# Statistics of v in a fused Mamba and channel-mix kernel: taken by ScalarE with sums as a second result, in place of VectorE's bn_stats

**Trace summary.** One profiled execution on the slowest core, in us unless ns is written; L12 is line 12 of the kernel. 1 busy time (PEld: TensorE's weight loads), 2 busy tenths in 40 slices (PEclk: granted clock), 3 DMA queues, 4 the chain that ended last, 5 costly groups with the idle time before them and its releaser, 6 DMA issues.

```text
span 900.3 us, 9229 instructions
## 1 busy us (share of the span) xinstructions
PE 826.5 (92%) x2450; PEld 399.1 (44%) x2450; DVE 875.7 (97%) x928; ACT 717.4 (80%) x1222; POOL 842.6 (94%) x410
## 2 busy tenths in 40 slices
PE   8987988999999999999999999999999999978996
PEld 5433434444444534444353444535344453533443
DVE  6998899999999999999999999999999999999997
ACT  5887778878887888888888888887888788877774
POOL 2998799998999999999999999999999999999993
PEclk9998999999999999999999999999999999999999
DMA  4645444544544545555455544454544444555421
GB/s 129 220 161 181 141 146 151 186 155 164 177 163 160 174 155 192 159 175 167 152 180 174 189 165 152 147 189 163 173 164 166 153 166 160 177 157 170 159 70 36
DMA packets 55798, 144.40 MB, mean 160 GB/s; under 512 B 5146, under 2 KB 22594, under 8 KB 55746
## 3 DMA queue, kind: packets, MB, share of 16 engines
q1 hardware_dynamic: 54098, 143.78, 48.3%
q10 hardware_dynamic: 1648, 0.03, 0.1%
HBM read 138.55 MB, written 5.24 MB: 160 GB/s over the span
## 4 chain that ended last, share of the span: by engine, by line
DVE 41%; issue 23%; POOL 14%; ACT 13%; PE 7%; DMA 2%; DVEq 0%; POOLq 0%; ACTq 0%; SPq 0%
DVE h L890 26%; POOL prod L413 9%; DVE dbu L784 9%; ACT da L717 3%; PE y_acc L1067 3%; POOL dbu L424 2%; ACT hn L524 2%; ACT L540 2%; ACT dt L493 2%; DVE bn L774 1%; DVE yg L795 1%; DMA bc<-bc_scratch 1%; PE misc L1151 1%; POOL dtu L432 1%; ACT L544 1%
## 5 line engine op out<-in xcount | busy, mean ns | idle before, releaser
L413 POOL TENSOR_TENSOR prod<-h,bc 128x1024 f32<-128x1024 f32 x254 | 596.6, 2378 | 36.4 <-DVE h L890 34.9
L890 DVE TENSOR_TENSOR_SCAN h<-da,dbu 128x512 f32<-128x512 f32 x512 | 593.4, 1202 | 11.6 <-ACT da L717 10.5
L1067 PE MATMUL y_acc<-prod,ident 128*128 128x512 f32 x1024 | 481.2, 600 | 30.3 <-POOL prod L413 30.0
L717 ACT ACTIVATE da<-dt,neg_a 128x512 f32<-128x512 f32 x512 | 348.3, 686 | 144.6 <-DVE h L890 142.8
L1067 PEld LDWEIGHTS y_acc<-prod,ident 128*128 128x128 f32 x1024 | 185.8, 190 | 264.2 <-issue 181.8
L784 DVE TENSOR_TENSOR dbu<-dtu_ps,bc 128x1024 f32<-128x1024 f32 x183 | 219.1, 1198 | 0.0
L424 POOL TENSOR_TENSOR dbu<-dtu,bc 128x1024 f32<-128x1024 f32 x71 | 168.7, 2376 | 0.0
L1151 PE MATMUL misc<-hT,tap_wT 128*128 128x512 f32 (+1 forms) x240 | 115.8, 596 | 3.1 <-ACT hT L493 2.0
L1151 PEld LDWEIGHTS misc<-hT,tap_wT 128*128 128x128 f32 x240 | 44.5, 190 | 63.8 <-issue 50.3
L1104 PE MATMUL misc<-xz,xp_wT 128*128 128x512 f32 x60 | 32.1, 662 | 23.7 <-ACT gates L673 16.2
L432 POOL TENSOR_TENSOR dtu<-dt,xz 128x1024 f32<-128x1024 f32 x15 | 35.7, 2377 | 0.0
(11 more groups left out here) (183 smaller groups left out, 749.8 us busy)
## 6 DMA issues: line engine op xcount, KB each, us to landing
bc<-bc_scratch SPq DMA_DIRECT2D x127, 1024.0 KB, 5.3
xr<-in_L_attn_x SPq DMA_DIRECT2D x16, 256.0 KB, 3.1
out<-o SPq DMA_DIRECT2D x15, 256.0 KB, 5.0
bc_scratch<-low SPq DMA_DIRECT2D x16, 64.0 KB, 5.0
bc<-bc_scratch SPq DMA_DIRECT2D x1, 512.0 KB, 4.1
h<-in_L_attn_in_proj_w SPq DMA_DIRECT2D x2, 128.0 KB, 3.6
out<-v SPq DMA_DIRECT2D x2, 128.0 KB, 2.2
out_w<-in_L_attn_out_proj_w SPq DMA_DIRECT2D x1, 128.0 KB, 3.9
```

The source lines that it names most:

```text
L413: nc.gpsimd.tensor_tensor(prod[:, t % PROD_RING], h[:, t % H_RING], c_row(t), ALU.mult).then_inc(prod_made, 1)
L717: nc.scalar.activation(da[:, half], dt[:, u % 2, half], ACT.Exp, scale=neg_a[:, half, s:s + 1]).then_inc(da_made, 1)
L890: nc.vector.tensor_tensor_scan(h[:, t % H_RING, half], da[:, half], dbu[:, t % DBU_RING, half], 0.0, ALU.mult, ALU.add).then_inc(scanned, 1)
L1067: last = nc.tensor.matmul(y_acc[:, half], ident[:], prod[:, t % PROD_RING, half], start=False, stop=(s == S - 1))
```

**Starting point.**

- median of 3 runs: 901.47 us (901.42 to 901.94)
- the profiled execution's own time: 902.07 us
- its span: 900.3 us
- VectorE (DVE) busy: 875.7 us, 97%
- GpSimd (POOL) busy: 842.6 us, 94%
- TensorE (PE) busy: 826.5 us, 92%
- ScalarE (ACT) busy: 717.4 us, 80%
- ScalarE idle before L717, released by the scans: 142.8 us
- VectorE idle before L890, released by `da`: 10.5 us
- ScalarE, VectorE, GpSimd busy from 472 to 480 us: 7.94, 7.83, 8.00 us of 8
- the same from 480 to 518 us: 30.26, 38.00, 37.44 us of 38

**Reference program.**

```python
def ln(x): m, s = mean(x), var(x); return (x - m) / sqrt(s + 1e-5)

h = ln(x)                                   # front
v = h + mamba(ln(h, gamma, beta))           # scan of 16 states over 512 steps, output projection
x1 = x + ln(v)                              # <- the mean and variance of v over 128 channels
f = ln(x1)
r = sigmoid(mix_r(f)); k = square(relu(mix_k(f)))
out = x1 + ln(r * (k @ W_v))
```

**Modification.** v leaves PSUM on ScalarE in four tiles, each with its row sum as a second result (`accum_out`), where one instruction moved all four. In the first slot of the next step ScalarE writes the means and the negated means from the sums, waits for these, and squares the four tiles with the negated mean as bias, again with a row sum each, which is the sum of centred squares that bn_stats gave. The squares themselves go into `xs` and are not read. VectorE's two passes in step 23 are gone; the next reader waits for the squares.

```diff
--- before.py
+++ after.py
@@ -51,11 +51,10 @@
 
     "hn": (-26,1), "ht": (-23, 1), "conv_out0": (-19, 0), "conv_out1": (-17, 0), "z_out0": (-16, 0),
     "z_out1": (-15, 0), "silu": (-14, 1), "low": (-12, 0), "soft": (-9, 1), "dtu_copy": (-2, 1),
-    "x_scale": (13,1), "v_out": (21, 1), "x1_scale": (27, 0), "f_scale": (44, 1), "ft": (47, 1), "key_out": (49, 0), "key_sq": (49, 1),
+    "x_scale": (13,1), "v_out": (21, 1), "v_square": (22, 0), "x1_scale": (27, 0), "f_scale": (44, 1), "ft": (47, 1), "key_out": (49, 0), "key_sq": (49, 1),
     "tanh": (50, 1), "o_scale": (69, 0),
 
     "bn_front": (-46, 1), "bn_mid": (34, 1), "gate_y": (18, 2), "take_o": (52, 0), "bn_out": (55,2),
-    "bn_attn": (23, 1),
 
     "value": (50, 1), "xproj": (-13, 0), "outproj": (20, 0), "dt0": (-11, 0), "dt1": (-10, 0), "front_tr": (-23, 0),
     "conv0": (-21, 0), "conv1": (-19, 0), "back_tr": (46, 1), "key": (48, 0), "z0": (-17, 1), "z1": (-16, 1),
@@ -68,7 +67,7 @@
 POINT_AT = {"log_var": (-40, 1), "rstd": (-39, 0), "shift": (-40, 0)}
 
 MOVED = {
-    ("outproj", 14): (243, 0), ("v_out", 14): (243, 1), ("bn_attn", 14): (244, 0), ("take_o", 12): (245, 0),
+    ("outproj", 14): (243, 0), ("v_out", 14): (243, 1), ("v_square", 14): (244, 0), ("take_o", 12): (245, 0),
     ("bn_out", 12): (245, 2), ("log_var", 18): (244, 1), ("rstd", 18): (244, 1), ("shift", 18): (243, 0),
     ("x1_scale", 14): (245, 1), ("x1_add", 14): (245, 0), ("bn_mid", 14): (248, 0), ("f_scale", 13): (246, 1),
     ("back_tr", 13): (248, 0), ("ft", 13): (247, 1), ("key", 13): (248, 1), ("key_out", 13): (248, 0), ("key_sq", 13): (249, 0),
@@ -93,7 +92,7 @@
 
 
 AFTER = {"x_scale": LAST, "v_out": LAST, "take_o": KEPT[0], "bn_out": KEPT[0], "o_scale": KEPT[0], "out_add": KEPT[0], "out_store": KEPT[0]} | {
-    name: LAST for name in ("gate_y", "outproj", "take_v", "bn_attn", "x1_scale", "x1_add", "bn_mid", "f_scale", "back_tr",
+    name: LAST for name in ("gate_y", "outproj", "take_v", "v_square", "x1_scale", "x1_add", "bn_mid", "f_scale", "back_tr",
                             "ft", "key", "key_out", "key_sq", "gate", "tanh", "value")}
 PLACED = WEIGHTS | {("value_out", 250, 1): KEPT[0], ("value_out", 254, 0): KEPT[1]}
 for stages, count in ((AT, UNITS), (POINT_AT, POINTS)):
@@ -226,6 +225,8 @@
         stat = bn[:].rearrange("p k (j c) -> p (k j) c", j=2)
         mean, square_sum = stat[:, :, 1], stat[:, :, 2]
         neg_mean = sb("neg_mean", [P, 16])
+        v_sum = sb("v_sum", [P, TILES])
+        v_center = sb("v_center", [P, TILES])
         lns = sb("lns", [P, 20])
         r = sb("r", [P, STAT_RING, 20])
         shift = sb("shift", [P, STAT_RING, 16])
@@ -268,7 +269,7 @@
         bc_in = [sem(f"bc_in{i}") for i in range(BC_RING)]
         out_stored = [sem(f"out_stored{i}") for i in range(2)]
         last_stored = [sem(f"last_stored{i}") for i in range(2)]
-        bn_front, bn_attn, bn_mid, bn_out = sem("bn_front"), sem("bn_attn"), sem("bn_mid"), sem("bn_out")
+        bn_front, bn_mid, bn_out = sem("bn_front"), sem("bn_mid"), sem("bn_out")
         stat_read, ln_made, rstd_made, shift_made = sem("stat_read"), sem("ln_made"), sem("rstd_made"), sem("shift_made")
         first_ln, first_rstd, first_hn, first_tr, first_ht = (sem("first_ln"), sem("first_rstd"), sem("first_hn"),
                                                               sem("first_tr"), sem("first_ht"))
@@ -280,7 +281,7 @@
         first_silu = sem("first_silu")
         da_made, dbu_dve, dbu_pool = sem("da_made"), sem("dbu_dve"), sem("dbu_pool")
         scanned, prod_made, y_added, y_gated = sem("scanned"), sem("prod_made"), sem("y_added"), sem("y_gated")
-        x_scaled = sem("x_scaled")
+        x_scaled, v_meant, v_squared = sem("x_scaled"), sem("v_meant"), sem("v_squared")
         x1_scaled, x1_made, f_made = sem("x1_scaled"), sem("x1_made"), sem("f_made")
         key_squared, o_scaled, out_made = sem("key_squared"), sem("o_scaled"), sem("out_made")
 
@@ -495,7 +496,7 @@
             def log_var(p):
                 if p < UNITS:
                     act.wait_ge(bn_front, p + 1)
-                for point, semaphore in ((ATTN_POINT, bn_attn), (MID_POINT, bn_mid), (OUT_POINT, bn_out)):
+                for point, semaphore in ((ATTN_POINT, v_squared), (MID_POINT, bn_mid), (OUT_POINT, bn_out)):
                     for u in point:
                         if point[u] == p:
                             act.wait_ge(semaphore, u + 1)
@@ -574,6 +575,7 @@
                     act.wait_ge(rstd_made, u + 1)
                     if u > 0:
                         act.wait_ge(filled[bank_of("outproj", u - 1)], count_of("outproj", u - 1))
+                    wait(act, v_squared, u)
                     for j in range(TILES):
                         last = nc.scalar.activation(xs[:, j, :], xr[:, u % X_RING, j, :], ACT.Identity,
                                                     scale=r[:, u % STAT_RING, 16 + j:17 + j])
@@ -581,7 +583,25 @@
                 u = unit_at("v_out", t, slot)
                 if u is not None:
                     wait(act, x1_scaled, u)
-                    evacuate("outproj", u, v[:].rearrange("p j d -> p (j d)"), ACT.Identity)
+                    b = bank_of("outproj", u)
+                    act.wait_ge(filled[b], count_of("outproj", u))
+                    wait(act, v_squared, u)
+                    for j in range(TILES):
+                        last = nc.scalar.activation(v[:, j], misc[b][:, j * P:(j + 1) * P], ACT.Identity,
+                                                    accum_out=v_sum[:, j:j + 1])
+                    last.then_inc(drained[b], 1)
+                u = unit_at("v_square", t, slot)
+                if u is not None:
+                    wait(act, stat_read, ATTN_POINT[u])
+                    act.wait_ge(drained[bank_of("outproj", u)], count_of("outproj", u))
+                    nc.scalar.activation(mean[:, 0:TILES], v_sum[:], ACT.Identity, scale=1.0 / P)
+                    nc.scalar.activation(v_center[:], v_sum[:], ACT.Identity, scale=-1.0 / P).then_inc(v_meant, 1)
+                    act.wait_ge(v_meant, u + 1)
+                    for j in range(TILES):
+                        last = nc.scalar.activation(xs[:, j], v[:, j], ACT.Square, bias=v_center[:, j:j + 1],
+                                                    accum_out=square_sum[:, j:j + 1])
+                        if j == TILES - 1:
+                            last.then_inc(v_squared, 1)
                 u = unit_at("x1_scale", t, slot)
                 if u is not None:
                     act.wait_ge(drained[bank_of("outproj", u)], count_of("outproj", u))
@@ -793,10 +813,6 @@
                     else:
                         dve.wait_ge(first_silu, 1)
                     nc.vector.tensor_tensor(yg[:], y_acc[:], xz[:, u % XZ_RING, 1], ALU.mult).then_inc(y_gated, 1)
-                u = unit_at("bn_attn", t, slot)
-                if u is not None:
-                    dve.wait_ge(drained[bank_of("outproj", u)], count_of("outproj", u))
-                    statistics(v, 0, bn_attn, ATTN_POINT[u])
                 u = unit_at("take_o", t, slot)
                 if u is not None:
                     b = bank_of("value", u)
```

**Effect.** Change in run time: +2.9%.

| | before | after |
|---|---|---|
| median | 901.71 us (901.42 to 902.23, 4 runs) | 928.21 us (927.20 to 929.87, 4 runs) |
| ratio, 95% interval | | 1.029 (1.0276 to 1.0303) |
| span of the profiled execution | 900.3 us | 925.4 us |
| VectorE busy | 875.7 us | 868.9 us |
| ScalarE busy | 717.4 us | 750.1 us |

The change made the kernel 26.5 us slower, 2.9%. The forecast was 950 us, 48.5 us slower.

A forecast was written before the change was run, and what follows sets the result against it. VectorE was taken to bound the kernel, with ScalarE setting the pace where the change acts. Added work of 1.0 + 2.0 + 0.4 = 3.4 us in 14 units, plus about 1 us, gave 901.5 + 49 = 950 us (930 to 970).

The forecast's parts named there:

- What bounds the change: Up to the exponential at 478.70 ScalarE runs without a gap and sets the pace; VectorE waits 0.17 us for it.
- VectorE busy with the scans for nearly all of its time: Whole kernel: VectorE is busy 97% of the span, nearly all of it with the scans.
- What the saved passes are worth: bn_stats of v, 0.74 us a unit, 11.0 us in all: removing it only becomes waiting, no saving.
- The rival that ScalarE's idle fifth takes up the work: Added work fits ScalarE's idle time, nothing stalls, VectorE's 11.0 us come off: 890 us; chance of faster 0.04.
- the price of the added work: ScalarE's added work delays the exponential at 478.70 and every scan behind it by 3.4 us in each of 14 units.
- Four pieces of v in place of one: ScalarE's evacuation of v: 1.6 us by the hn pieces in place of 0.57, so 1.0 us more.
- The squares with their sums: ScalarE, ahead of its run: four squares at 1.6 us plus 0.4 for sums and a write's wait, 2.0 us.
- The two small operations: ScalarE, ahead of its unbroken run: two small operations at 0.21 us each, 0.4 us.
- The wait of 0.42 us: ScalarE before the exponential at 471.36: absorbs some added work, but sum outputs may cost as much; not subtracted.
- The fifteenth unit: Moved to the end of the kernel, it costs about 1 us.

**Why the prediction was right in its mechanism and wrong in its size.**

The main cause of the 26.5 us (928.2 us beside 901.7) is this: in steps 21 to 24 of each unit (a unit is one sequence, a step one of its 16 scan states) VectorE waits for the decays `da` of ScalarE, the new work lengthens ScalarE's unbroken run there by 1.80 us, and the work taken off VectorE there was worth nothing.

**What bounds the change: right.** The prediction held that in steps 21 to 24 of a unit it is ScalarE that sets the pace, although VectorE is busy 97% of the span and ScalarE 80%. Measured, this stretch of ScalarE grew by 1.80 us in the unit at 470 us of the trace before and 481 us of the trace after (10.83 us after, 9.03 before), and the kernel grew by about that in each of 14 units: from the softplus at 50 us to the one at 796 us (before) and 821 us (after), the profiled run lost 25.2 us, and its whole span grew by 25.1. That is 1.80 us a unit in the mean, but the mean is helped by two units: nine lost 1.68 to 1.79 us, three 1.3 to 1.5, and two 2.5 and 2.8, for a reason told further down. VectorE's waits for the decays went from 10.5 to 39.8 us. One reading behind this step was off: the prediction had VectorE busy with the scans for nearly all of its time, but they are 593.4 of its 875.7 us. Nothing in the sum rested on it.

**What the saved passes are worth: right, nothing.** With the passes left out and no work in their place the kernel took 900.98 us beside 901.81 (ratio 0.9992, 0.9982 to 1.0001), not 890 us, which VectorE's busy time would have given; with the passes kept beside the new squares it took 929.89 us, where the change took 928.21 (ratios to the kernel before 1.0304 and 1.0290, intervals overlapping). Each time the 0.66 us of a unit only changed places with waiting: 0.17 against 0.83 us in the first pair, 1.08 against 0.42 us in the second.

The Trainium skill, in Perfetto Trace Analysis, "Identifying the Most-Contended Engine", says to optimize the engine with the highest occupancy first. Here that would be VectorE with its 97%, but 11.0 us of its work removed changed the time by no more than the noise. The same page's "Optimization Strategy" says that the most contended engine can change from one regime of a kernel to another and that the gaps within a regime should be read. The trace agrees: of the 44.6 us that VectorE waits before its scans after the change, 39.8 us end with `da` from ScalarE.

**The rival that ScalarE's idle fifth takes up the work: wrong, except for 0.42 us.** Its idle time lies between other exponentials. Only one wait of 0.42 us stood in this stretch, and it did take up work: with v in four pieces with sums and nothing else changed, the kernel took 901.99 us beside 902.37.

**The step that failed: the price of the added work.** The prediction put 3.4 us on a unit; it was 1.80 us. It priced every tile by the four tiles of hn, the normalized input of a later sequence, that ScalarE makes in step 22. The measured times below run from the start of the first piece to the start of what follows. The groups of hn and of the scaling of x in the kernel before (busy us, mean ns of one, idle before), then four tiles of x in its timeline:

```profile
L524 ACT ACTIVATE hn<-xr,shift,r 128x128 f32<-128x128 f32 x56 | 22.9, 479 | 0.0
...
L578 ACT ACTIVATE xs<-xr,r 128x128 f32<-128x128 f32 x60 | 19.0, 388 | 0.0
```
```profile
441.88 1.26 ACT L578 ACTIVATE xs<-xr,r 128x128 f32<-128x128 f32 x4
```

- Four pieces of v in place of one: 1.0 us forecast, 0.42 us measured (1.00 us in place of 0.58). The four tiles of hn last 1.63 us from the start of the first to the end of the last. But hn takes a bias and a scale from memory for each partition and lasts 0.479 us a tile; a piece of v takes neither and lasts 0.265 us, one every 0.25 us with its read.
- The squares with their sums: 2.0 us forecast, 1.56 measured (from 482.58 to 484.14 us in the profile after), one every 0.39 us. The right row was the scaling of x, which also has one operand for each partition: 0.388 us a tile, one every 0.29 us. The read of the sum adds some 0.10 us to that, four times. So the 0.4 us that the prediction had set for the sums came out, but by luck: it came from no row, and it was meant to hold the wait for a write as well. It stood on a base of 1.6 us where 1.17 was right.
- The two small operations: 0.4 us forecast, 0.33 measured.
- The wait of 0.42 us that stood in the stretch was named but not subtracted: it was set off against sums that might cost as much again. They did not, and the wait was absorbed whole.

With 1.56 + 0.33 = 1.89 us for squares and small operations, 0.42 + 1.89 - 0.42 = 1.89 us. Another 0.1 went because the exponential that had waited now overlapped the end of the instruction before it. The four terms (0.58, 0.44, 0.07 and 0.42 us) explain nearly all of the miss: 3.4 - 1.8 = 1.6 us, 14 x 1.6 = 22 us, and 950 - 928 = 22.

The Trainium skill, in ScalarE: Activation LUTs, "What ACT_TABLE_LOAD costs", gives 186 ns + 0.833 ns a column for an ACTIVATE with immediates, some 93 ns for each per-partition operand, and an overlap of 93 ns between neighbours. By it the estimates at 128 columns are 386 and 479 ns with one and two such operands, and the trace has 388 and 479. With none the estimate is 293 ns; the pieces of v out of PSUM measured 265, so there the trace decides.

**It is the length of the stretch, not the place of the work in it.** With the squares moved behind the second exponential of step 22 the time was 930.27 us, its ratio to the kernel before 1.0307 beside 1.0290 with intervals that overlap; the wait moved from step 22 (1.17 us) to step 23 (1.27 us). With three tiles of hn (1.16 us) taken out of the stretch, the ratio to the kernel before fell from 1.029 to 1.021, some 7 us, and units without a slow x projection (below) lost about 0.77 us less each. That is less than 1.16 us, since softplus also follows an exponential that waits for VectorE's scan, and VectorE's wait before step 24 went from 1.08 only to 0.30 us. With hn moved to another step instead it stayed at 929.32 us, since a wait of 0.58 us came where hn now stood.

**A part that nobody forecast.** The fifteenth unit, forecast at about 1 us, lies behind the last of these softplus, and all that lies there grew by 0.2 us. But two units lost 2.47 and 2.77 us (from softplus to softplus) where the others lost 1.3 to 1.8, about 1.7 us together. In the first of them TensorE waited 2.06 us for `gates`, and from 520 to 530 us its granted clock was 0.86 in the mean, so for part of it at 1.2 instead of 2.4 GHz; four matmuls of the x projection took 3.64 us, the output projection came later, and v waited 0.60 us for it. The rows of the kernel after: busy times by stretch, with the granted clock third from the right, then two rows of TensorE, the slow x projection and one of a unit that lost 1.78 us, and one of ScalarE:

```profile
510.00:520.00 10.00, 10.00 (x27) 4.55 (x27) 10.00 (x10) 7.58 (x13) 10.00 (x6) 1.00 0.58 196
520.00:530.00 10.00, 7.94 (x34) 4.90 (x33) 10.00 (x13) 8.63 (x10) 8.88 (x5) 0.86 0.75 229
```
```profile
527.18 3.64 PE L1120 MATMUL misc<-xz,xp_wT 128*128 128x512 f32 x4 [2.06 <-ACT gates L693]
...
638.30 1.95 PE L1120 MATMUL misc<-xz,xp_wT 128*128 128x512 f32 x4 [2.07 <-ACT gates L693]
```
```profile
536.98 0.28 ACT L590 ACTIVATE v<-misc 128x128 f32<-128x128 f32 x1 [0.60 <-issue]
```

The other traces bear the clock out. Over the eight profiles (both kernels and the six experiments) 26 of the 128 x projections took 2.42 to 3.78 us, all of them with a mean granted clock of 0.50 to 0.79 over their time; the other 102 took 1.88 to 1.98 us at 1.00. Where the clock fell elsewhere, as at 387, 442 and 664 us in the kernel after, the units lost 1.7 to 1.8 us like the rest.

The change had also lengthened TensorE's wait ahead of the x projection: in every second unit from 300 us on it was 1.44 to 1.51 us before, and no x projection there took over 2 us; after it was 1.83 to 2.07 us, and two of five x projections there took 3.64 and 3.47 us. Whether the longer wait brings the lower clock no run shows. The runs of the change differ in the same way: 927.20 and 927.42 us at a mean clock of 0.984, 929.00 and 929.87 us at 0.981 and 0.979. That the clock is the reason for the two units was read from the traces and not tested by a run of its own.

**What to carry to other kernels.**

Before work is moved from the busiest engine to one that looks idle, read the timeline of both in the steps that the work stands in: if the receiver runs there without a gap and the giver waits at its end, the move costs the full length of the new work, less what waits take up, and saves nothing. To price the new work, take a row of the same kind, with the same number of per-partition operands and the same source, and the distance from start to start in a run of four rather than the duration of one; then subtract the waits that stand in the stretch. A run with the work removed and nothing in its place shows at once what a saving can be worth at best.

**What the runs showed of the hardware.**

- A sum as a second result of ScalarE costs an instruction of its own, 0.186 us (squares) and 0.199 us (pieces of v) long in the mean, but it overlaps both neighbours and adds only about 0.10 us (squares every 0.39 us with it, scaled tiles of the same size and operands every 0.29 us without).
- After a wait of 2.06 us of TensorE the same four 128x512 matmuls took 2.84 and 3.64 us in some units and 1.96 us in another with the same wait, with a granted clock down to 0.82 where they took longer. In the eight profiles every x projection that took over 2 us had a granted clock below 1.00 and every other one 1.00. Why the clock fell in some of these units and not in others with the same wait was not found.
